# Two halves of the heads, staggered by a block in a chunked delta-rule recurrence

**Profiler page.** How to read it: one execution, slowest core, us unless ns; L and a number is a source line. 1 busy time by engine, 2 the same in 40 slices (tenths; PEclk the granted TensorE clock), 3 DMA queues, 4 the chain that set the end, 5 groups by cost and what they waited for, 6 DMA issues and landing times. The chain is left out here.

```text
span 3008.0 us, 57441 instructions
## 1 busy us (share of the span) xinstructions
PE 2714.6 (90%) x18366; PEld 2291.7 (76%) x18366; DVE 2046.7 (68%) x5887; ACT 1191.7 (40%) x2377; POOL 1441.0 (48%) x1214
## 2 busy tenths in 40 slices
PE   8999999999995888988898988989865898699999
PEld 6888888888885777777787777877754777588887
DVE  5767868767783777777767777677746887533333
ACT  4454454454542222222222222222257876433333
POOL 3545345355365877677767777677622231000000
PEclk9999999999997999899989999899967999899999
DMA  5564664665557544344434444444455552400000
GB/s 123 143 198 134 164 178 136 171 177 141 172 149 250 199 184 184 138 172 175 160 137 184 183 184 178 159 183 183 172 214 196 208 191 106 168 8 10 14 10 14
DMA packets 417363, 454.86 MB, mean 151 GB/s; under 512 B 122496, under 2 KB 367232, under 8 KB 393856
## 3 DMA queue, kind: packets, MB, share of 16 engines
q1 hardware_dynamic: 417152, 452.22, 44.8%
HBM read 321.49 MB, written 131.14 MB: 150 GB/s over the span
## 5 line engine op out<-in xcount | busy, mean ns | idle before, releaser
L355 PE MATMUL pa_ps<-pa_x_hi,pa_w_hi 128*128 128x512 f32 x1296 | 507.5, 392 | 9.6 <-ACT pa_y L298 5.4
L355 PE MATMUL pa_ps<-pa_x_lo,pa_w_hi 128*128 128x512 f32 x1296 | 504.9, 390 | 0.0
L355 PE MATMUL pa_ps<-pa_x_hi,pa_w_lo 128*128 128x512 f32 x1296 | 504.9, 390 | 0.0
L438 DVE SCALAR_TENSOR_TENSOR pa_cv<-pa_y,pa_taps,pa_cv 128x2048 f32<-128x2048 f32 x144 | 355.9, 2472 | 17.8
L748 POOL TENSOR_TENSOR pb_gb<-pb_gb,pb_ng 128x448 f32<-128x448 f32 (+6 forms) x448 | 330.8, 783 | 57.8 <-DMA pb_ng<-scratch_ng 55.9
L1069 DVE TENSOR_TENSOR pb_tmp<-pb_gb,pb_ps 128x112 f32<-128x112 f32 (+6 forms) x1792 | 328.2, 220 | 19.4 <-POOL pb_gb L748 8.1
L1074 DVE TENSOR_TENSOR pb_ps<-pb_ps,pb_tmp 128x112 f32<-128x112 f32 (+6 forms) x1792 | 331.3, 226 | 6.3 <-DVE pb_tmp L1069 3.2
L943 PEld LDWEIGHTS pb_ps<-pb_Gm,pb_XT 128*128 128x128 f32 x2048 | 253.0, 199 | 68.9 <-issue 39.2
L355 PEld LDWEIGHTS pa_ps<-pa_x_hi,pa_w_hi 128*128 128x128 f32 x1296 | 243.6, 188 | 68.0 <-ACT pa_y L298 10.3
L732 POOL TENSOR_TENSOR pb_UT<-pb_UT,pb_crow 128x1024 f32<-128x1024 f32 x120 | 281.8, 2359 | 21.0 <-DMA pb_crow<-scratch_crow 20.3
L355 PEld LDWEIGHTS pa_ps<-pa_x_hi,pa_w_lo 128*128 128x128 f32 x1296 | 243.6, 188 | 51.2
(11 more groups left out here) (191 smaller groups left out, 5453.1 us busy)
## 6 DMA issues: line engine op xcount, KB each, us to landing
pb_crow<-scratch_crow SPq DMA_DIRECT2D x30, 2048.0 KB, 9.6
pb_gb<-scratch_pairs SPq DMA_DIRECT2D x64, 896.0 KB, 8.4
pa_o_ng<-scratch_beta SPq DMA_DIRECT2D x16, 1024.0 KB, 7.9
scratch_ng<-pa_o_ng SPq DMA_DIRECT2D x16, 1024.0 KB, 4.5
scratch_A<-pa_o_A SPq DMA_DIRECT2D x16, 1024.0 KB, 4.5
scratch_vt<-pa_o_vt SPq DMA_DIRECT2D x16, 1024.0 KB, 4.5
scratch_q<-pa_o_q SPq DMA_DIRECT2D x16, 1024.0 KB, 6.9
scratch_g<-pa_o_g SPq DMA_DIRECT2D x16, 1024.0 KB, 8.0
```

Of the source, the lines that this page charges most:

```text
L355: last = nc.tensor.matmul(out, w[:, mat, k, :], xx[:, k, b * S:(b + 1) * S], start=(k == 0 and n == 0), stop=(k == KT - 1 and n == 2))
L438: nc.vector.scalar_tensor_tensor(out=out, in0=yy[:, :, k:k + S], scalar=tap(k), in1=out, op0=ALU.mult, op1=ALU.add).then_inc(s_tap, 1)
```

**Old kernel.**

- time, median of 3 runs: 3010.08 us (3008.52 to 3022.21)
- profiled execution: 3009.76 us, span 3008.0 us
- PE busy: 2714.6 us (90%)
- DVE busy: 2046.7 us (68%)
- POOL busy: 1441.0 us (48%)
- ACT busy: 1191.7 us (40%)

**Computes.**

```python
def step(St, inp):
    q_t, k_t, v_t, a_t, b_t = inp
    err = jnp.einsum('bhvk,bhk->bhv', St, k_t) - v_t
    St = a_t[..., None] * St - (b_t[..., None] * err)[..., None] * k_t[:, :, None, :]
    o_t = jnp.einsum('bhvk,bhk->bhv', St, q_t)
    return (St, o_t)
...
o = _delta_rule(q, k, v, a, beta)
...
x = _layernorm(x + attention(x))
x = _layernorm(x + ffn(x))
```

**Modification.** The two halves of the heads no longer reach a block or a chunk boundary together. Half 1 runs a block and a boundary behind half 0: its last block of chunk c-1 is solved among the first blocks of half 0 in chunk c, its state update and state products come after block 1 of half 0, and those of half 0 come between blocks 1 and 2 of half 1. All engines get this order as a `cycle`; one lone block of half 1 follows the last cycle. Semaphores of the blocks are split by half. A tile `ngx` holds a copy of the gates that half 1 still needs when the next chunk's are loaded. The fills are changed: two ahead of each pair of transposes of X, one ahead of each state product, none ahead of `cross` and `state`. ScalarE and the transfers follow the same order. The diff, cut to its core (removed orders are those of the `chunk` functions above):

```diff
-        FILL = [0, 0, 0, 0, 2, 0, 2, 4]
+        FILL = [2, 2, 2, 2, 2, 2, 2, 2]
...
+            def cycle(c, lower, upper, p, kind):
+                at, at_d = T_START + T_CH * c, D_START + D_CH * c
+                more = kind != LAST
+                def rescale(n, hf):
+                    pool.wait_ge(s_tp, at + T_X[hf][n] + 2)
+                    xx = X[:, HALF * hf:HALF * (hf + 1), 0:BL * (n + 1)]
+                    by = rr[p][:, 0, HALF * hf:HALF * (hf + 1), n + 1:n + 2].broadcast_to([P, HALF, BL * (n + 1)])
+                    tt(xx, xx, by, ALU.mult).then_inc(s_rs[hf], 1)
+                less_v(c, at_d - D_CH + D_S[3], 0)
                 with_gates(c, 1)
+                pool.wait_ge(s_rl[p], 32 * lower + 32)
+                rescale(0, 0)
                 if more:
                     pool.wait_ge(s_crl, 32 * c + 16)
+                    pool.wait_ge(s_dp, at_d - D_CH + D_S[3] + 1)
                     decay(0)
+                masked(at + T_LATER[0][1], 1, 0)
+                if more:
                     decay(1)
                 with_gates(c, 2)
+                rescale(1, 0)
                 if more:
+                    decay(2)
+                    decay(3)
+                with_gates(c, 3)
+                rescale(2, 0)
+                less_v(c, at_d + D_S[7], 1)
+                rescale(0, 1)
+                masked(at + T_LATER[1][1], 1, 1)
+                if more:
+                    pool.wait_ge(s_crl, 32 * c + 32)
+                    pool.wait_ge(s_dp, at_d + D_S[7] + 1)
+                    decay(4)
+                    decay(5)
+                    decay(6)
+                rescale(1, 1)
+                if more:
+                    decay(7)
+                    with_gates(c + 1, 0)
+                rescale(2, 1)
+                if more:
+                    masked(at + T_FIRST[0][1], 0, 0)
+                    masked(at + T_FIRST[1][1], 0, 1)
...
+                act.wait_ge(s_ngl, 16 * (c + 1))
+                if kind != FIRST:
+                    act.wait_ge(s_sv, scaled(c - 1, 3, 1))
+                nc.scalar.activation(ngx[:, :, :], ng[:, HALF:HB, CH // 2:CH], ACT.Copy).then_inc(s_ngx, 1)
...
-                def x_transposes(n, hf):
-                    if FILL[2 * n + hf]:
-                        busy(bank_t(at_t, t_xt(n, hf, more)), FILL[2 * n + hf])
...
-                    if n + 1 < NBL:
-                        busy(bank_d(at_d, d_cross(n, hf, more)), 3)
...
+            def x_transposes(at, past, c, n, hf):
+                t = T_X[hf][n]
+                if FILL[2 * n + hf]:
+                    busy(bank_t(at, t), FILL[2 * n + hf])
...
+                def products(first, pk):
+                    for r in range(2):
+                        pe.wait_ge(s_de, at_d + D_STATE[first // 2 + r] + 4 + 4)
+                        for j in (first + 2 * r, first + 2 * r + 1):
+                            state_products(at_d, D_S[j], pk, j, past_d.get(D_S[j], 1), fill=1)
+                x_transposes(at, past, c, 0, 0)
+                key(T_LATER, p, 1, 0, 0)
+                cross(at, at_d, past_d, c, 0, 0)
+                key(T_LATER, p, 1, 0, 1)
                 if more:
+                    pe.wait_ge(s_kq[1 - p], 32 * upper + 32)
+                next_gram(0)
+                if kind != FIRST:
+                    x_transposes(at, past, c - 1, 3, 1)
+                next_gram(1)
+                if kind != FIRST:
+                    state(at, at_d, 2)
+                next_gram(2)
+                x_transposes(at, past, c, 1, 0)
+                if kind != FIRST:
+                    state(at, at_d, 3)
+                cross(at, at_d, past_d, c, 1, 0)
+                next_gram(3)
+                if kind != FIRST:
+                    products(4, p)
+                else:
                     for j in range(4, 8):
+                        state_products(at_d, D_S[j], p, j, past_d.get(D_S[j], 1))
+                x_transposes(at, past, c, 2, 0)
+                if kind != FIRST:
+                    cross(at, at_d, past_d, c - 1, 3, 1)
+                cross(at, at_d, past_d, c, 2, 0)
+                key(T_LATER, p, 1, 1, 0)
+                x_transposes(at, past, c, 0, 1)
+                key(T_LATER, p, 1, 1, 1)
+                cross(at, at_d, past_d, c, 0, 1)
+                key_transposes(0)
+                key_transposes(1)
+                x_transposes(at, past, c, 3, 0)
+                key_transposes(2)
+                key_transposes(3)
+                if more:
+                    state(at, at_d, 0)
+                    key(T_FIRST, 1 - p, 0, 0, 0)
+                x_transposes(at, past, c, 1, 1)
+                if more:
+                    state(at, at_d, 1)
+                cross(at, at_d, past_d, c, 1, 1)
+                if more:
+                    products(0, 1 - p)
+                x_transposes(at, past, c, 2, 1)
+                cross(at, at_d, past_d, c, 3, 0)
+                cross(at, at_d, past_d, c, 2, 1)
+                if more:
+                    key(T_FIRST, 1 - p, 0, 0, 1)
+                    key(T_FIRST, 1 - p, 0, 1, 0)
+                    key(T_FIRST, 1 - p, 0, 1, 1)
...
+                gates = ng[:, HALF * hf:HALF * (hf + 1), BL * n:BL * (n + 1)]
+                if hf and n >= NBL // 2:
+                    dve.wait_ge(s_ngx, c + 1)
+                    gates = ngx[:, :, BL * n - CH // 2:BL * (n + 1) - CH // 2]
...
+            def cycle(c, lower, upper, p, kind):
                 at = D_START + D_CH * c
+                past = D_PAST[kind]
+                solve(c, 0, 0, early=1 if kind == FIRST else 0)
+                if kind != FIRST:
+                    cross(at - D_CH, {}, c - 1, 3, 0, 1 - p)
+                    cross(at - D_CH, {}, c - 1, 2, 1, 1 - p)
+                    solve(c - 1, 3, 1)
+                cross(at, past, c, 0, 0, p)
+                solve(c, 1, 0)
+                if kind != FIRST:
+                    state(at, c - 1, 2)
+                    state(at, c - 1, 3)
+                cross(at, past, c, 1, 0, p)
+                solve(c, 2, 0)
                 for j in range(4, 8):
+                    start(at, p, j, past.get(D_S[j], 1))
+                first_v(at, c, 1)
+                solve(c, 0, 1)
+                if kind != FIRST:
+                    cross(at, {}, c - 1, 3, 1, 1 - p)
+                cross(at, past, c, 2, 0, p)
+                solve(c, 3, 0)
+                cross(at, past, c, 0, 1, p)
+                solve(c, 1, 1)
+                if kind != LAST:
+                    state(at, c, 0)
+                    state(at, c, 1)
+                cross(at, past, c, 1, 1, p)
+                solve(c, 2, 1)
+                if kind != LAST:
+                    dve.wait_ge(s_rl[1 - p], 32 * upper + 32)
+                    dve.wait_ge(s_os[1 - p], 16 * upper + 16 * (1 - p))
+                    for j in range(4):
+                        start(at, 1 - p, j)
+                    first_v(at, c + 1, 0)
...
+            over_cycles(dve, cycle)
+            at = D_START + D_CH * NCH
+            cross(at - D_CH, D_PAST[LAST], NCH - 1, 3, 0, 1)
+            cross(at - D_CH, D_PAST[LAST], NCH - 1, 2, 1, 1)
+            solve(NCH - 1, 3, 1, early=-1)
+            cross(at, {}, NCH - 1, 3, 1, 1)
```

More of the change, by code:

```diff
@@ L530, in recurrence @@
         s_cr = m.sem("cr")
-        s_xc = m.sem("xc")
+        s_xc = [m.sem(f"xc{i}") for i in range(2)]
         s_gw = [m.sem(f"gw{i}") for i in range(2)]
@@ L557, in recurrence @@
         T_START, T_CH = 12, 32
[L558 to L570, removed]
-        FILL = [0, 0, 0, 0, 2, 0, 2, 4]
+        T_X = [[0, 9, 12, 20], [15, 25, 27, 5]]
+        T_LATER = [[2, 3], [14, 17]]
+        T_FIRST = [[24, 29], [30, 31]]
+        T_GRAM = [4, 7, 8, 11]
+        T_KT = [18, 19, 22, 23]
+        T_PAST = [{4: 3}, {}, {3: 2, 6: 3, 10: 2, 17: 3, 21: 4, 28: 9}]
+        D_START, D_CH = 6, 32
+        D_CROSS = [[0, 9, 15, 30], [16, 25, 31, 14]]
+        D_STATE = [17, 21, 1, 5]
+        D_S = [26, 27, 28, 29, 10, 11, 12, 13]
+        D_PAST = [{0: 9, 13: 2}, {}, {16: 9, 25: 5, 31: 15}]
+        FIRST, MIDDLE, LAST = range(3)
+        FILL = [2, 2, 2, 2, 2, 2, 2, 2]
         all_decays = Gm[:, :, :, :, :].rearrange("p g a i t -> p (g a i t)").rearrange("p (c x) -> p c x", c=NCH)
@@ L629, in feed_forward_weights, with store_o @@
                                  weight_piece(ff_views, k // 4, k % 4)).then_inc(s_fw[k % 4], 16)
[L631 to L651, removed]
+            def store_o(c, p, at):
+                sp.wait_ge(s_de, at + D_CROSS[1][3] + 1 + 4)
+                sp.dma_start(flat(scr["o"][c, :, :, :]), flat(O[p][:, :, :])).then_inc(s_os[p], 16)
@@ new lines, in cycle @@
+            def cycle(c, p, kind, more2):
+                at, at_d = T_START + T_CH * c, D_START + D_CH * c
+                if kind != FIRST:
+                    sp.wait_ge(s_x[1], solved(c - 1, 3))
+                    load_gb(c, 3)
+                if kind == MIDDLE:
```

(204 more changed lines are left out.)

282 lines of the change are left out of this document (76 added, 206 removed).

**Effect.** Run time went down by 3.1%.

The changed kernel takes 2920.03 us (2907.43 to 2923.74) against 3009.3 us for the kernel before in the same comparison (medians); the ratio, of the means, is 0.9688, 95% interval 0.9648 to 0.9728. Its profiled execution has a span of 2922.0 us. Nearly all of the difference lies in the recurrence.

A forecast was written before the change was run, and what follows sets the result against it. TensorE's 64 us a cycle was the floor; about 8 us of GpSimd waits made about 72.5, 5.9 less. Sixteen cycles give 94 us, minus some 6 for the lone block, net 88: 2922 us, range 2865 to 2985.

The forecast's parts named there:

- The fear that fewer fills would drop the clock: Recurrence: 21 fills fewer, TensorE at half speed for a third of it, cycle past 83 us, kernel 3090 us; slower 0.11.
- a cycle at 72.5 us: Steady recurrence: TensorE's 64 us plus about 8 us of waits, about 72.5 us a cycle, 5.9 less than before.
- 64 us of TensorE as a floor: Each cycle: cutting fills takes 6.4 us off TensorE's 70.4, leaving 64 us as the new floor.
- 8 us of waits on GpSimd's chain of masks and gates: Each cycle: in-order GpSimd puts next-chunk masks ahead of gates of blocks 1 and 2; about 8 us above the 64.
- 5.9 us a cycle over sixteen: Steady recurrence: 5.9 us less a cycle than the 78.4 us chunk; sixteen cycles give 94 us.
- The count of updates: Recurrence, 1000 to 2000 us: 204 state updates, sixteen to a chunk, read as 12.75 chunks of 78.4 us.
- 45 fills a chunk: TensorE in the recurrence: fills cut from about 45 to 24 a chunk, at 0.303 us each 6.4 us less.
- the lone last block of half 1: End of the recurrence: half 1's last block runs alone and gives back some 6 us.
- The net forecast: Recurrence: 94 us won over sixteen cycles, some 6 us given back at the end, net 88 us.

**Why the time came out as forecast, and which steps did not.**

**The main cause.** The kernel became 3.1% faster (2920.03 against 3009.3 us, ratio 0.9688) because half 1's blocks fill the time in which VectorE waited for TensorE, and because fill matmuls that stood ahead of results could then go, 22 of 46 a chunk. The time from chunk to chunk over fifteen chunks fell from 80.1 to 71.4 us: the new order with the old fills takes 76.1 us, and the cut of the fills in the new order the other 4.7. VectorE's waits ahead of state updates, boundary products and cross products, nearly all of them on TensorE, fell from 17.7 us a chunk (225.3 us of idle time in 12.75 chunks) to 5.7 us a cycle (80.0 us in 14.0). Waits at other places took back 4.7 us, so the net is 7.3 us less waiting a cycle by this count. The clock is not the cause: single chunks at full clock took 76.55 us before and 68.00 after, and VectorE worked for 60.22 and 59.40 us of them.

**Stagger and fills work together.** In the old order the cut of the fills, from 46 to 24 a chunk, alone made the kernel 3.7% slower (3132.41 against 3020.02 us, 86.8 us a chunk), at a granted clock of 0.84 instead of 0.97. In the new order with the old fills the kernel was 1.4% faster than before (2980.0 against 3020.02 us, ratio 0.9864). With the stagger and the cut it is 3.1% faster, and with no fills in the cycles at all it takes 2920.5 us at a steady clock of 0.97. So in the staggered order TensorE's own work goes with a clock that nearly holds, and there the fills can go, which is worth 4.7 us a cycle (76.1 against 71.4 us). Without any fill it got through 9237 recorded matmuls in 980 us, against 7554 in the old order with 24 fills a chunk; but quicker chunks also mean more matmuls in the same time, so the count doesn't tell cause from effect. The fear that fewer fills would drop the clock was true of the old order and not of the new.

The Trainium skill, "TensorE: Matmul & The Clock Gate", Part 1, says that "the default state is throttled, and activity releases the throttle". By that rule, these two traces agree: with 24 fills a chunk the granted clock was 0.98 in the order that packs more of TensorE's own work into the time, and 0.84 in the other. A stretch of the kernel before doesn't fit it: TensorE was busy in all of 19 us and its clock stood at 0.50 (1527 to 1546 us).

**The cycle: right in size, by a reason that fell.** The forecast put a cycle at 72.5 us, made of 64 us of TensorE as a floor and 8 us of waits on GpSimd's chain of masks and gates. It measured 71.4 us. Neither part held. With no fills, at least 37.5 us less of TensorE's work in 980 us, the cycle was 71.0 us, and at full clock 66.88 instead of 68.00 us: TensorE's load is not a floor to which waits are added. With the gates of block 1 applied earlier, VectorE's wait for gates fell from 38.0 to 4.1 us in 980 us, its wait ahead of the state updates rose from 48.9 to 73.8 us, and the kernel took 2918.55 us. What the traces do show is that at full clock VectorE works for 59.40 of 68.00 us and waits for the other 8.6, and that with no fills, where TensorE is busy for only 58.10 of 66.88 us, it still waits for 7.6. What holds it for that time is argued: most likely the chain that a solved block goes through, from VectorE by ScalarE's copy, TensorE's transposes and products and back. No run shortens that chain, so the cause stays open; taking away both the gates' wait and the fills in one kernel was not tried.

**The gain of the steady part was mis-sized.** The forecast took 5.9 us a cycle over sixteen, 94 us. It was 130.3 us over fifteen. The cycle was 1.1 us shorter than forecast; the larger part is that a chunk before took 80.1 us on average, not 78.4: the first interval alone was 91.5 us (955.88 to 1047.40 us), and three later ones were about 86 us, at a granted clock of 0.88, where a chunk at full clock took 76.55. The count of updates missed that: 204 updates in 1000 us were read as 12.75 chunks, but the stretch opened at 1000 us, shortly ahead of the updates at 1029.43, and held those at 1987.92, which are twelve intervals of 79.9 us. The same count made 45 fills a chunk of what the code has as 46. A stretch cut at the same mark at both ends would have given it.

**The end was mis-sized most.** The forecast gave the lone last block of half 1 about 6 us. The end of the recurrence, from the last chunk boundary of half 0 on, grew from 74.2 to 114.1 us, 39.9 us. The forecast priced that one block; what it left out is that half 1's last boundary comes later too. VectorE's subtraction of v, once a chunk for each half, marks it. Half 1's last one followed half 0's by 12.5 us before and by 54.5 us after (2029.68 and 2084.22 us), where a steady cycle at full clock has 36.0. From there to the last output it took 61.8 us before and 59.6 after. So all of the growth stands ahead of half 1's last boundary: by this count 23.5 us go with the stagger itself, which has to run out, and 18.5 us with what slows the last cycle.

Two things slow it, each shown by a run. ScalarE sums the weights for a later stage between its copies, in order, and the first sum waits 5.57 us for its transfer while TensorE sits idle for 9.27 us: without these sums and their transfers the end took 96.65 us instead of 114.13, 17.5 us less. And TensorE then ran at a granted clock of 0.64: with more fills in the last cycle alone the clock was 0.86, the end took 100.05 us, 14.1 us less, and the kernel 2902.23 us. The two were not tried together. Nor can they be subtracted from the 39.9 us: the kernel before sums the weights in its last chunk too, there without a wait for a transfer, and its end ran at a granted clock of 0.75. What they cost it was not measured.

**The sum.** The net forecast was 88 us and 88.3 us came off the recurrence in the traces. The two errors, 36 us too little won in the steady part and 34 us too little given back at the end, cancelled by luck; the total says less for the forecast than it seems to.

**What to carry to other kernels.**

When two independent halves of a recurrence meet the same boundary together, offset them by one step, and count the waits of the engine with the most work before and after. Look again at whatever was put in to fill waits: fills that hold the clock in one order may be needless in the next, and those that stand ahead of results cost path. Cost the first and the last iteration of a skewed loop by themselves, by how far the late half is behind, and with all that shares their in-order engines.

**What the runs showed of the hardware.**

TensorE's busy share does not tell its clock, as matmuls at the lower clock count as busy for longer. In the old order with 24 fills a chunk it was busy for 858 of 980 us at a granted clock of 0.84; in the staggered order without fills for 848 of 980 us at 0.97, in which it did the work of 13.8 chunks instead of 11.3 (71.0 and 86.8 us each). In the kernel before there is a stretch in which it was busy throughout and still stood at the lower level, 1.2 of 2.4 GHz. Windows row of the kernel before, 1527 to 1546 us:

```profile
1527.00:1546.00 19.00, 19.00 (x83) 17.12 (x84) 7.21 (x36) 1.40 (x3) 9.98 (x10) 0.50 0.14 56
```

What let the clock fall there, with no idle time ahead of it longer than 0.30 us since 1505 us, is open. The gap of 9.27 us in the last cycle of the changed kernel, with transposes of 1.97 us behind it, is the plain case.
